# A decoder layer in one launch: three projections in fp32 without parts, routing ranks for two sequences at once, 14 routed sequences and a dense pair, and a tail whose stages run in turn

## What was changed

Four things. The operands of three projections (the latents from xT, the cross-attention's q, k, v, and its output) are no longer split: the weights wa and xw and the activations stay fp32, one product for each 128 rows of the contraction in place of three. The ranks are computed for two sequences at once, with one comparison, one count and one reduction for the pair, and a multiplication on GpSimd; the casts move to ScalarE. TC goes from 4 to 2, which makes 14 routed sequences, 35 tiles, and 2 dense sequences; the dense square moves in part from ScalarE to GpSimd. The pipeline ends with step 15; the rest of the cross-attention, the split of wpj, the tables, the tiles, the dense pair and the rows then stand one after the other in each engine's list. The order inside a step is another one too.

```diff
-TC = 4
+TC = 2
+PAIRS = TC // 2
...
             def mla_latents(i):
-                have(pe, a_xs, i, 2, 2)
+                have(pe, d_x, i, 16, 16)
                 freed(pe, a_oT, i, NCA, 1)
-                terms = []
-                for k in range(KT_D):
-                    terms += [(xTh[:, k, :], wah[:, k, :]), (xTh[:, k, :], wal[:, k, :]), (xTl[:, k, :], wah[:, k, :])]
-                split_matmul(ob[:, 0:320], terms).then_inc(p_a, 1)
+                split_matmul(ob[:, 0:320], [(xT[:, k, :], wa[:, k, :]) for k in range(KT_D)]).then_inc(p_a, 1)
...
             def xat_qkv(i):
-                have(pe, b_xs, i, 2, 2)
-                have(pe, w_xs, i, 2, 2)
-                for lo, hi, t0 in ((0, 256, 0), (256, 384, 2)):
-                    terms = []
-                    for k in range(KT_D):
-                        terms += [(xch[:, t0 + k, :], xwh[:, k, lo:hi]), (xch[:, t0 + k, :], xwl[:, k, lo:hi]),
-                                  (xcl[:, t0 + k, :], xwh[:, k, lo:hi])]
-                    last = split_matmul(mb[:, lo:hi], terms)
-                last.then_inc(q_qkv, 1)
+                have(pe, b_xs, i, 1, 1)
+                have(pe, d_c, i, 16, 16)
+                split_matmul(mb[:, 0:256], [(x1T[:, k, :], xw[:, k, 0:256]) for k in range(KT_D)])
+                split_matmul(mb[:, 256:384], [(ctxT[:, k, :], xw[:, k, 256:384]) for k in range(KT_D)]).then_inc(q_qkv, 1)
...
-                split_matmul(mb[:, 0:D], terms).then_inc(q_y, 1)
+                split_matmul(mb[:, 0:D], [(OTx[:, k, :], xw[:, k, 384:640]) for k in range(KT_D)]).then_inc(q_y, 1)
...
-            def mla_split(i):
-                have(dve, a_xs, i, 2, 1)
-                dve.tensor_tensor(xTl[:], xT[:], f32(xTh[:]), ALU.subtract).then_inc(a_xs, 1)
-
...
-            def xat_split_ctx(i):
...
-            def xat_split_x(i):
...
-            def xat_out_lo(i):
...
             def route_hot(i):
-                have(dve, r_top, i, 1, 1)
-                dve.tensor_copy(topf[:, i, :], topi[:, 0:2]).then_inc(r_hot, 1)
-                if sparse(i):
-                    have(dve, r_hot, i, 1, 1)
-                    if i > 0:
-                        dve.wait_ge(r_ct, i)
-                    dve.tensor_scalar(oh[:], eidx[:], topf[:, i, 0:1], None, ALU.is_equal).then_inc(r_oh, 1)
-                    have(dve, r_oh, i, 2, 1)
-                    dve.scalar_tensor_tensor(ohs[:], eidx[:], topf[:, i, 1:2], oh[:], ALU.is_equal, ALU.add).then_inc(r_oh, 1)
+                n = sparse_batch(i)
+                if n:
...
+                    dve.tensor_tensor(ohp[:, 0:n], eidx[:].unsqueeze(1).unsqueeze(1).to_broadcast([128, n, TOPK, E]),
+                                     topf[:, i + 1 - n:i + 1, :].unsqueeze(3).to_broadcast([128, n, TOPK, E]),
+                                     ALU.is_equal).then_inc(r_oh, 1)
...
             def route_slots(i):
-                if sparse(i):
-                    have(dve, r_t1, i, 1, 1)
-                    for a in range(2):
-                        if a or i:
-                            dve.wait_ge(r_sl, 2 * i + a)
-                        dve.scalar_tensor_tensor(slotj[:], eidx[:], topf[:, i, a:a + 1], slots[:], ALU.is_equal, ALU.mult,
-                                                 accum_out=slotf[:, i, a:a + 1]).then_inc(r_sl, 1)
-                    have(dve, r_sl, i, 2, 2)
-                    dve.tensor_copy(slotu[:, i, :], slotf[:, i, :]).then_inc(r_u, 1)
+                n = sparse_batch(i)
+                if n:
+                    dve.wait_ge(r_pr, i // BATCH + 1)
+                    dve.tensor_reduce(slotf[:, i + 1 - n:i + 1, :], slotp[:, 0:n], AX.X, ALU.add).then_inc(r_sl, 1)
...
+            def route_pick(i):
...
+                    gp.tensor_tensor(slotp[:, 0:n], ohp[:, 0:n],
+                                     slots[:, 0:n, :].unsqueeze(2).to_broadcast([128, n, TOPK, E]), ALU.mult).then_inc(r_pr, 1)
...
         def pipeline(eng, step):
 
-            for j in range(-2, B + 5):
+            for j in range(-2, B):
                 step(j)
...
             pipeline(pe, step)
-            for r in later_rounds(): tile_round(r)
-            for e in range(E):
-                hidden(e)
-                if e > 0:
-                    project(e - 1)
-            project(E - 1)
+            xat_values(14, 0)
...
+            route_count(15)
+            token_ids()
+            tile_T(0)
+            tile_T(1)
+            tile_hidden(0)
+            tile_T(2)
+            tile_hidden(1)
+            tile_T(3)
+            tile_hidden_T(0)
+            tile_hidden(2)
+            tile_T(4)
+            tile_hidden_T(1)
+            tile_project(0)
...
+            tile_project(34)
+            hidden(0, 0)
+            hidden(0, 1)
+            project(0, 0)
...
+            project(0, 7)
...
-            for e in range(E):
-                square(e)
-                if e > 0:
-                    accumulate(e - 1)
-                for i in beside(e):
-                    row_add(i)
-                    row_stats(i)
-                    if i > 0:
-                        row_norm(i - 1)
...
+            accumulate(0, 7)
+            pair_stats(0)
+            pair_norm(0)
+            row_add(0)
+            row_stats(0)
+            row_add(1)
+            row_stats(1)
+            row_norm(0)
+            row_add(2)
+            row_stats(2)
+            row_norm(1)
...
+            def expert_square(b, e, m):
...
+                gp.tensor_tensor(hsq[:, m, 0:256], hr[:, m, 0:256], hr[:, m, 0:256], ALU.mult).then_inc(f_q, 1)
...
+            pair_rstd(0)
+            row_gather(0)
+            row_gather(1)
+            row_gather(2)
+            row_gather(3)
+            row_rstd(0)
+            row_gather(4)
...
+            store_row(0)
+            load_row(2)
+            store_row(1)
+            load_row(3)
...
```

More of the change, by code:

```diff
@@ L411, in decoder_layer @@
         c_out = [sem(f"c_out{k}") for k in range(2)]
-        f_ld = sem("f_ld")
+        f_ld = [sem(f"f_ld{b}") for b in range(PAIRS)]
+        f_nm = sem("f_nm")
         f_hi = sem("f_hi")
@@ new lines, in _ @@
+            store_x2(14)
+            store_x2(15)
+            load_table()
+            tile_store(0)
+            tile_store(1)
+            tile_store(2)
+            tile_store(3)
+            tile_store(4)
+            tile_store(5)
+            tile_store(6)
+            tile_store(7)
+            tile_store(8)
+            tile_store(9)
+            tile_store(10)
+            tile_store(11)
+            tile_store(12)
+            tile_store(13)
+            tile_store(14)
+            tile_store(15)
@@ new lines, in _ @@
+            tile_store(16)
+            tile_store(17)
+            tile_store(18)
+            tile_store(19)
+            tile_store(20)
+            tile_store(21)
+            tile_store(22)
+            tile_store(23)
+            tile_store(24)
+            tile_store(25)
+            tile_store(26)
+            tile_store(27)
+            tile_store(28)
+            tile_store(29)
+            tile_store(30)
+            tile_store(31)
+            tile_store(32)
+            tile_store(33)
@@ L590, in _ @@
+            tile_store(34)
+            load_rows(0)
             load_row(0)
             load_row(1)
[L592 to L597, removed]
+            store_row(0)
+            load_row(2)
+            store_row(1)
+            load_row(3)
+            store_row(2)
+            load_row(4)
@@ new lines, in _ @@
+            store_row(3)
+            load_row(5)
+            store_row(4)
+            load_row(6)
+            store_row(5)
+            load_row(7)
+            store_row(6)
+            load_row(8)
+            store_row(7)
+            load_row(9)
+            store_row(8)
+            load_row(10)
+            store_row(9)
+            load_row(11)
+            store_row(10)
+            load_row(12)
+            store_row(11)
+            load_row(13)
+            store_row(12)
+            store_row(13)
@@ new lines, in route_count @@
+                    counted(before, 0, 0, 0, 1, True, False)
+                    counted(every, 0, 0, 1, n + 1, False, False)
+                    counted(every, 0, 1, 1, n + 1, False, False)
+                    for s in range(1, n):
+                        counted(before, s, 0, s, s + 1, False, False)
+                        counted(every, s, 0, s + 1, n + 1, False, False)
+                        counted(every, s, 1, s + 1, n + 1, False, False)
+                    for s in range(n):
+                        last = counted(before, s, 1, s, s + 1, False, True)
@@ new lines, in hidden, with project @@
+                    split_matmul(sa[m][:, 0:256], terms).then_inc(f_h, 1)
+            def project(b, e):
+                u = b * E + e
+                pe.wait_ge(f_sq, 2 * u + 2)
+                if u < 2:
+                    pe.wait_ge(t_y, NT)
+                else:
+                    pe.wait_ge(f_ac, 2 * (u - 1))
```

(468 more changed lines are left out.)

1159 lines of the change are left out of this document (645 added, 514 removed).

## The program it belongs to

```python
def mla(x):                                   # 16 heads, causal within 128 tokens
    q = rmsnorm(x @ wq_a) @ wq_b              # 192 latents -> 16 x (128 + 64 rotated)
    ckv = x @ wkv_a                           # 64 latents of k and v, 64 rotated of k
    ...
    return softmax(q k^T * scale, causal) v @ wo

def xattn(X, ctx):                            # 32 query heads of 8, 8 key heads
    q, k, v = X @ Wq.T + bq, ctx @ Wk.T + bk, ctx @ Wv.T + bv
    ...
    return softmax(q k^T / sqrt(8), masks) v @ Wo.T + bo

def ffn(x):
    top_vals, top_idx = top_k(x @ w_router, 2)
    w_tok = zeros((N, 8)).at[rows, top_idx].add(softmax(top_vals))
    h = square(relu(einsum('nc,ecd->ned', x, w_fc)))
    y = einsum('ned,edc->nec', h, w_proj)
    return einsum('nec,ne->nc', y, w_tok)

x = layernorm(x + mla(x))
x = layernorm(x + xattn(x, ctx))
x = layernorm(x + ffn(x))
```

## Where the time went without the edit

| | before |
|---|---|
| time, median of 3 | 849.18 us (847.7 to 852.0) |
| profiled execution | 853.93 us, span 852.1 us |
| granted TensorE clock, mean | 0.948 |
| busy: TensorE, VectorE, ScalarE, GpSimd | 729.3, 671.3, 423.6, 457.6 us |
| chain that ended last, by engine | VectorE 41%, TensorE 33%, issue 15% |
| 400 to 550 us: busy TensorE, VectorE, ScalarE, GpSimd | 142.75, 144.72, 84.51, 96.27 us of 150 |
| 720 to 760 us (tiles): the same | 34.95, 20.11, 23.60, 15.17 us of 40 |
| 800 to 852 us (dense experts, rows): the same | 31.03, 35.40, 14.37, 24.09 us of 52 |
| transposition of the last sequence after its first normalisation, in the chain | at 665.89 us |
| first dense product, in the chain | at 777.20 us |

### One profiled run, no edit

One profiled execution on the slowest core, in us unless ns is written; L12 is line 12 of the kernel. 1 busy time (PEld: TensorE's weight loads), 2 busy tenths in 40 slices (PEclk: granted clock), 3 DMA queues, 4 the chain that ended last, 5 costly groups with the idle time before them and its releaser, 6 DMA issues.

```text
span 852.1 us, 17029 instructions
## 1 busy us (share of the span) xinstructions
PE 729.3 (86%) x5628; PEld 631.6 (74%) x5628; DVE 671.3 (79%) x1610; ACT 423.6 (50%) x989; POOL 457.6 (54%) x613
## 2 busy tenths in 40 slices
PE   2748888989999999999999999999967788987981
PEld 2537777877878888787888878788866667876871
DVE  1425677889999999999999999999988555545785
ACT  0413345564646465464646546465545355655440
POOL 0024357575676756567675656757555634513661
PEclk9958999999999999999999999999979799998997
DMA  8150000002010001001010110100000122323331
GB/s 311 68 203 20 19 3 20 20 8 16 13 20 8 20 9 27 19 9 20 9 20 10 25 19 9 20 9 14 8 17 26 38 76 69 109 68 107 106 103 62
DMA packets 33556, 37.41 MB, mean 44 GB/s; under 512 B 7392, under 2 KB 30816, under 8 KB 32832
## 3 DMA queue, kind: packets, MB, share of 16 engines
q1 hardware_dynamic: 30064, 29.11, 11.5%
q0 software_dynamic: 3408, 7.23, 3.1%
HBM read 27.98 MB, written 8.34 MB: 43 GB/s over the span
## 4 chain that ended last, share of the span: by engine, by line
DVE 41%; PE 33%; issue 15%; ACT 4%; POOL 3%; DMA 2%; DVEq 0%; SPq 0%; POOLq 0%; ACTq 0%
DVE Px L1463 7%; PE qb L639 5%; PE ob L639 5%; DVE QT L1379 4%; PE sa L639 4%; PE mb L639 4%; PE sa L682 3%; DVE xTl L1340 2%; DVE slotj L1544 2%; PE sx L777 2%; DVE Pa L1384 2%; DVE rcos L1370 2%; DVE mxx L1466 1%; DVE PTa L1732 1%; PE ob L703 1%
## 5 line engine op out<-in xcount | busy, mean ns | idle before, releaser
L1851 POOL TENSOR_TENSOR Px<-Px,mxx 128x512 f32<-128x512 f32 x128 | 133.0, 1045 | 70.0 <-DVE mxx L1466 69.7
L1123 ACT ACTIVATE Px<-Px 128x512 f32<-128x512 f32 x128 | 80.6, 631 | 53.9 <-POOL Px L1851 53.7
L1131 ACT ACTIVATE PTx<-sx 128x512 f32<-128x512 f32 x128 | 76.1, 595 | 55.8 <-PE sx L777 55.1
L1840 POOL TENSOR_TENSOR Qs<-rcos,rsin 128x256 f32<-128x256 f32 x64 | 46.6, 728 | 89.8 <-DVE rcos L1370 89.7
L1845 POOL TENSOR_TENSOR Pa<-Pa,mxa 128x512 f32<-128x512 f32 x64 | 67.0, 1046 | 51.2 <-DVE mxa L1391 51.2
L1466 DVE TENSOR_REDUCE mxx<-Px 128x4 f32<-128x512 f32 x128 | 87.8, 686 | 4.4
L1463 DVE TENSOR_TENSOR Px<-sx,comb 128x512 f32<-128x512 f32 x128 | 87.0, 680 | 3.7 <-PE sx L767 3.4
L777 PE MATMUL sx<-ident,Px 128*128 128x128 f32 x512 | 80.0, 280 | 0.3 <-ACT PTx L1131 0.2
L682 PE MATMUL sa<-KT,QT 128*128 128x128 f32 x512 | 70.6, 282 | 3.0 <-ACT PTa L1089 2.0
L703 PEld LDWEIGHTS ob<-kv,PTa 128*128 128x128 f32 x512 | 64.7, 195 | 6.7 <-issue 2.8
L682 PEld LDWEIGHTS sa<-KT,QT 128*128 128x128 f32 x512 | 65.7, 197 | 5.4 <-DVE QT L1379 3.3
(11 more groups left out here) (292 smaller groups left out, 2159.2 us busy)
## 6 DMA issues: line engine op xcount, KB each, us to landing
stage<-in_wqnT SPq DMA_DIRECT2D x1, 2048.0 KB, 11.2
stage<-in_wo SPq DMA_DIRECT2D x1, 2048.0 KB, 13.1
xT<-in_xT SPq DMA_DIRECT2D x16, 128.0 KB
stage<-in_wfc SPq DMA_DIRECT2D x1, 2048.0 KB, 7.8
stage<-in_wpj SPq DMA_DIRECT2D x1, 2048.0 KB, 12.1
x_res<-in_x SPq DMA_DIRECT2D x16, 128.0 KB
ctxT<-in_ctxT SPq DMA_DIRECT2D x16, 128.0 KB
x_hbm<-x SPq DMA_DIRECT2D x16, 128.0 KB, 3.0
```

The costliest lines, as they stand in the source:

```text
L1123: act.activation(Px[:, n % NPX, :], Px[:, n % NPX, :], ACT.Exp, scale=XAT_SCALE).then_inc(b_ex, 1)
L1131: act.activation(PTx[:, n % 2, :], sx[1][:], ACT.Copy).then_inc(b_pT, 1)
L1851: gp.tensor_tensor(scores, scores, mxx[:, n, :].unsqueeze(2).to_broadcast([128, HC, 128]), ALU.subtract)\
```

## Measured

Run time went up by 4.1%.

The changed kernel takes 885.84 us (median of 4, 883.81 to 887.95) where the kernel before takes 849.57: 1.041 times as long, with a 95% interval of 1.038 to 1.043. It is slower, as forecast, but by 36 us and not by 10, and it lies above the range.

What follows compares the result with a forecast made beforehand. The prediction took TensorE as the loop's limit, with VectorE right behind. From 849 us it took 41 gained ahead of the tail and added 53 lost in it: about 860, predicted 859 us, range 836 to 884.

Steps and rivals of the forecast that it cites:

- 35 tiles: In the tail, run in turn: 35 tiles at the 2.24 us of the fastest stretch plus ends, 84 us.
- dense pair: In the tail, run in turn: the two dense sequences, estimated at 31 us.
- the 2.4 us that the prediction used: Loop: gain per step, from TensorE's 1.4 us saving and some of its 1.8 us of waiting; 36 us over 15 steps.
- The 6 us that VectorE was to lose: Loop: VectorE loses the xT split, three smaller splits and most small routing operations, about 6 us a step, only opening slack.
- three smaller splits: Loop, VectorE: three splits the same size as xT's, said to read PSUM, estimated at about 0.4 us each.
- gained up to the last first normalisation: Ahead of the tail: 41 us gained, 36 over 15 steps and 5 from tables and weight splits leaving the last step.
- bare last cross-attention: In the tail: the last cross-attention with no tiles beside it, estimated at 38 us.
- splits, tables, first gather: In the tail, in turn: splits, tables and the first gather, estimated at 16 us.
- 14 rows and the end: End of the tail: 14 rows, each a 2.14 us load plus about 2.6 us of VectorE, 4.7 us a row, 70 us.
- The strongest way to the other side: Loop at TensorE's bare 34.2 us a step gains 50 us, tail grows by only 30: about 829 us.

## Afterwards

### Why the prediction had the direction and missed the size

**Main cause.** The tail in turn costs about 60 us, and what the change gains ahead of the tail is only half of that. In the kernel before, 31 tiles ran beside the last two cross-attentions and 12 rows beside the dense experts. With nothing but this order changed, so that its own stages ran one after the other, the kernel before took 909 us in place of 853. In the changed kernel the same stages take 250 us from the last sequence's first normalisation to the end, where before took 186. For the last 77 us TensorE is idle and the rows run alone at 4.66 us each, 2.1 to 2.2 us of it a load that waits behind the store of an earlier row. With the rows put back beside the dense pair, and the dense square back on ScalarE, the changed kernel took 867 us in place of 886.

**The loop: the reason was wrong.** The prediction said that TensorE is the limit, and that it would save 1.4 us of a step because fp32 products are shorter than three split ones. On the whole they aren't. It had read 16 fp32 records in the timeline as 16 products; they are 8, each recorded twice. So a product of 256 columns costs 0.44 us and not 0.22, against three fp32r products at 0.12 us each. The Trainium skill, FP8 and Floating Point Precision, section TensorE Precision Notes, says that true fp32 takes four passes through the array; the trace agrees, 0.44 against 0.12 us for 256 columns. The output projection takes 0.86 us where six split products took 0.80, the latents 1.17 where they took 1.10, and q, k and v 1.31 us where the split ones took 1.50 and the prediction had 0.7. Together that is 3.35 us in place of 3.40. What held the loop was VectorE in the main: 1.4 of TensorE's 1.8 us of waiting in a step were for it. With the fp32 projections alone, the kernel before fell from 853 to 819 us and its steps from 37.2 to 35.5 us, while VectorE's busy time of a step fell by 2.7 us and TensorE's by 0.6. A step of the changed kernel that nothing disturbs takes 34.7 us, 2.5 less than before. That is the 2.4 us that the prediction used, got by a wrong path. The 6 us that VectorE was to lose were read nearly right (36.0 to 31.0 us busy in a step); one of the three smaller splits reads SBUF and not PSUM, at the same 0.4 us.

**The loop: the overlooked term.** With ranks for two sequences at once, the change puts four scatters in a row on GpSimd in every second step. Before, there were two in each. The prediction counted what pairing takes from VectorE and had no term for GpSimd, which was busy for only 64% of a step. But four scatters hold its list for 4.9 us, a subtraction stands behind them that TensorE waits for, and in one such step TensorE stood still for 2.9 us and then ran for 3 us at half its clock. These steps took 37.6 to 40.2 us. With the same scatters issued two a step, every step in the middle of the loop took 34.7 to 35.3 us and the kernel 861 us in place of 886. The five long steps account for 18 us of that, and a stall of unknown cause in one further step for 5 us. Over the 11 middle steps the two ate nearly the whole gain: 407.6 us against 408.4 before, and 384.0 with the scatters spread. The Trainium skill, DMA: Bandwidth & Descriptors, section Latency and other measured facts, puts the first byte of a transfer with descriptors from GpSimd at about 1 us, and names their emission as the reason; the first byte isn't in these rows, but each scatter holds GpSimd for 0.96 to 1.07 us, which fits.

**The sum.** The prediction had 41 us gained ahead of the tail and 53 us lost in it; the spans show 32 and 64.

| term | predicted us | measured us |
|---|---|---|
| gained up to the last first normalisation | 41 | 32 |
| bare last cross-attention | 38 | 45 |
| splits, tables, first gather | 16 | 17 |
| 35 tiles | 84 | 83 |
| dense pair | 31 | 28 |
| 14 rows and the end | 70 | 77 |

The 41 were 36 us from 15 steps and 5 us from what leaves the last step. Measured were 14 us in the first steps, whose cause was not looked for, 1 us in the 11 middle steps, and 17 us in the last. The tiles and the interval of a row were read well from the rows of before. The two terms that were 7 us short are those made of chains of small operations over several engines, each with its waits: the bare cross-attention ran at a granted clock of 0.84, and the first row waited for eight gathers in a row on GpSimd, 0.95 us each with about 0.3 us between them.

That the kernel with the scatters spread comes to 861 us, close to the forecast of 859, is luck: its trace gains 55 us ahead of the tail and loses 63 us in it, so that two terms are wrong by 14 and by 10 us and nearly cancel.

**The strongest way to the other side** was that the tail would grow by only 30 us and the loop fall to 34.2 us a step, TensorE's bare work. The loop came near it where no scatter stood: such a step took 34.7 us, with TensorE busy for 34.4 to 34.7. The tail did not: it grew by 64 us.

**What stays open.** One step of the changed kernel without scatters took 40.1 us, with ScalarE idle for 4.4 us for something that the trace doesn't name. The same operation stood for 4.9 us when the rows were put beside the dense pair, and no step showed it when the scatters were spread; it was not tried by itself. The paired ranks without the four scatters in a row, the other order inside a step, and loading the rows further ahead were not tried by themselves either.

### What to carry to other kernels

Stages that wait for different things belong beside each other: the rows need 4.66 us each alone and 4.7 with the dense pair beside them, so in turn each stage's waits are paid in full. When work for two rounds is batched, look at what the batch puts in a row on an engine that isn't the bottleneck, for what matters is how long its list is held ahead of an operation on the critical path, not its busy share. Before records are counted as products, compare their number with the products in the code.

### What the runs showed of the hardware that was not expected

A wait of TensorE can cost more than its length. After a standstill of 2.9 us in a loop at full clock the granted clock was 0.50 for the next 3 us, 1.2 in place of 2.4 GHz, and four transposes took 1.11 us. After a wait of 3.0 us in an earlier such step the clock stayed at 1.00, and the same four took 0.66 us.

The changed kernel has five such standstills, of 2.8 to 3.0 us each. Two left the clock at 1.00, and their steps took 37.6 and 37.8 us. Behind two others it was 0.50 for about 3 us, in steps of 39.0 and 39.2 us, and behind the fifth for about 7 us, in a step of 40.2 us. So steps with the same wait differ by up to 2.6 us.
